# Split weights kept in scratch memory by the first tile and loaded through GpSimd's queue by the seven others

## The diff under test

The first tile still loads the raw weights, splits them, and also stores both parts, 512 KB for a block, to a scratch tensor `w_split` in HBM. The seven other tiles load the two parts of a block by one DMA of GpSimd's queue into the same single buffer, once TensorE is done with the block before. Their raw loads, their ScalarE copies and VectorE subtractions of weights are gone; the splits of the adapters stay. To make room for the new semaphores, the last stage waits for its loads and stores per tile instead of per block.

```diff
+        w_dram = nc.dram_tensor("w_split", [FC, 3, P, 2 * N], F32R, kind="Internal").ap()
...
-        w_hi, w_lo = zip(*[pair(f"w{q}", [P, N]) for q in ("gate", "up", "down")])
+        w_both = [sb(f"w{q}", [P, 2, N], F32R) for q in ("gate", "up", "down")]
+        w_hi, w_lo = zip(*[(w[:, 0, :], w[:, 1, :]) for w in w_both])
...
 # SyncE
+            def store_w(c, q):
+                sp.wait_ge(lo[("wg", "wu", "wd")[q]], c + 1)
+                sp.dma_start(w_dram.bitcast(F32)[c, q], w_both[q][:].rearrange("p h n -> p (h n)").bitcast(F32))\
+                    .then_inc(out_ws[q], 16)
...
-                    if step in ("gate", "up") and t.has_chunk(j + 3):
+                    if step in ("gate", "up", "down") and t is not None and t.first():
+                        store_w(j, ("gate", "up", "down").index(step))
+                    if step in ("gate", "up") and t.first() and j + 3 < FC:
                         load_w(t, j + 3, GATE if step == "gate" else UP, t.count(FC, j + 2))
...
                 if 1 <= q < TILES - 2:
+                    sp.wait_ge(out_y[(q - 1) % 3], 16 * KD * ((q - 1) // 3 + 1))
                     for m in outputs_of(q - 1):
-                        sp.wait_ge(out_y[y_slot(q - 1, m)], 16 * ((q - 1) // 3 + 1))
                         load_x1(q + 2, m)
...
 # GpSimd
+            def load_split(t, c, q):
+                if c == FC:
+                    t, c = t.next(), 0
+                if t.first():
+                    return
+                pool.wait_ge(pe[("gate", "up", "down")[q]], t.count(FC, c))
+                if t.k == 1 and c == 0:
+                    pool.wait_ge(out_ws[q], 16 * FC)
+                nc.gpsimd.dma_start(w_both[q][:].rearrange("p h n -> p (h n)"), w_dram[c, q]).then_inc(in_ws[q], 16)
...
+                    if step in ("gate", "up", "down") and t is not None and t.has_chunk(j + 1):
+                        load_split(t, j + 1, ("gate", "up", "down").index(step))
...
 # ScalarE, round_w
-                act.wait_ge(in_w[a][q], 16 * fill)
-                copy(w_hi[q][:], w_raw[:, a, q, :]).then_inc(hi[name], 1)
+                if t.first() and c < FC:
+                    act.wait_ge(in_w[a][q], 16 * fill)
+                    wait(act, out_ws[q], 16 * c)
+                    copy(w_hi[q][:], w_raw[:, a, q, :]).then_inc(hi[name], 1)
...
 # VectorE, rest_w
-                dve.wait_ge(hi[name], t.count(FC, c + 1))
-                minus(w_lo[q][:], w_raw[:, a, q, :], w_hi[q][:]).then_inc(lo[name], 1)
+                if t.first() and c < FC:
+                    dve.wait_ge(hi[name], c + 1)
+                    minus(w_lo[q][:], w_raw[:, a, q, :], w_hi[q][:]).then_inc(lo[name], 1)
...
 # TensorE
+            def weights_ready(t, c, q):
+                if t.first():
+                    ten.wait_ge(lo[("wg", "wu", "wd")[q]], c + 1)
+                else:
+                    ten.wait_ge(in_ws[q], 16 * (FC * (t.k - 1) + c + 1))
...
-                ten.wait_ge(lo[("wg", "wu")[q]], t.count(FC, c + 1))
+                weights_ready(t, c, q)
```

More of the change, by code:

```diff
@@ L300, in adaln_ffn_kernel @@
         p_d = bank[4:8]
+        in_ws = [sem(f"in_ws{q}") for q in range(3)]
+        out_ws = [sem(f"out_ws{q}") for q in range(3)]
         in_w = [[sem(f"in_w{a}{q}") for q in range(3)] for a in range(2)]
@@ L317, in adaln_ffn_kernel @@
         in_d = [sem(f"in_d{a}") for a in range(3)]
-        in_x1 = [sem(f"in_x1{a}") for a in range(3 * KD)]
-        out_y = [sem(f"out_y{a}") for a in range(3 * KD)]
+        in_x1 = [sem(f"in_x1{a}") for a in range(3)]
+        out_y = [sem(f"out_y{a}") for a in range(3)]
         pe = {q: sem("pe_" + q) for q in ("gate", "up", "down", "cond", "router", "turn", "probs", "expand", "h",
@@ L481, in load_x1 @@
                 sp.dma_start(y_places[b], x1_dram[bass.ds(order[q], 1), m].rearrange("o p n -> p (o n)"))\
-                    .then_inc(in_x1[b], 16)
+                    .then_inc(in_x1[q % 3], 16)
             def early_loads(j):
@@ L505, in serve @@
                             load_w(Tile(0, 0), 2, DOWN, 1)
-                        elif t.has_chunk(j + 3):
+                        elif t.first() and j + 3 < FC:
                             load_w(t, j + 3, DOWN, t.count(FC, j + 2))
@@ L606, in store_y @@
                     sp.dma_start(out[m * P:(m + 1) * P, order[q] * N:(order[q] + 1) * N], y_places[b])\
-                        .then_inc(out_y[b], 16)
+                        .then_inc(out_y[q % 3], 16)
             for w in ("bg", "bu"):
@@ L611, in _ @@
             sp.dma_start(assign_i, assignments.to_broadcast([CL, D])).then_inc(in_assign, 16)
-            for w in ("wg", "wu", "wd", "ad"):
-                sp.wait_ge(lo[w], FC * TILES)
+            sp.wait_ge(lo["ad"], FC * TILES)
             load_d(2)
@@ L631, in _ @@
                 if 1 <= q < TILES - 2:
+                    sp.wait_ge(out_y[(q - 1) % 3], 16 * KD * ((q - 1) // 3 + 1))
                     for m in outputs_of(q - 1):
-                        sp.wait_ge(out_y[y_slot(q - 1, m)], 16 * ((q - 1) // 3 + 1))
                         load_x1(q + 2, m)
-            for b in range(3 * KD):
-                sp.wait_ge(out_y[b], 16 * len([q for q in range(TILES) if b // KD == q % 3]))
+            for a in range(3):
+                sp.wait_ge(out_y[a], 16 * KD * len(range(a, TILES, 3)))
         @block.gpsimd
@@ L892, in add_bias @@
             def add_bias(q):
+                act.wait_ge(in_x1[q % 3], 16 * KD * (q // 3 + 1))
                 for m in outputs_of(q):
                     b = y_slot(q, m)
-                    act.wait_ge(in_x1[b], 16 * (q // 3 + 1))
                     nc.scalar.activation(y_places[b], y_places[b], ACT.Identity, bias=row_bias[:, m:m + 1])\
@@ L1252, in down @@
                 ten.wait_ge(lo["act"], t.count(FC, c + 1))
-                ten.wait_ge(lo["wd"], t.count(FC, c + 1))
+                weights_ready(t, c, DOWN)
                 if c == 0:
```

## What the kernel has to compute

```python
def _L1_cond_ref(x, W_gate, W_up, W_down, A_gate, B_gate, A_up, B_up, A_down, B_down, lora_indices, layer_idx):
    ...
    gate = lora_add(jnp.einsum('bnh,fh->bnf', x, W_gate), x, A_gate, B_gate)
    up = lora_add(jnp.einsum('bnh,fh->bnf', x, W_up), x, A_up, B_up)
    act = jax.nn.silu(gate) * up
    down = lora_add(jnp.einsum('bnf,hf->bnh', act, W_down), act, A_down, B_down)
    return down
...
x = x + _L0_ffn_ref(_L0_cond_ref(x, itok_B_0_30, L0_cond_weights), ...)
x = x + _L1_ffn_ref(_L1_cond_ref(x, ...), L1_ffn_weight, L1_ffn_bias, L1_ffn_centroids, L1_ffn_assignments)
```

## Baseline

| | before |
|---|---|
| time, median of 3 (us) | 1312.88 (1312.35 to 1313.87) |
| profiled execution: time, span (us) | 1313.97, 1312.2 |
| TensorE matmul busy | 1302.6 us, 99% |
| VectorE, ScalarE, GpSimd busy | 54%, 44%, 18% |
| DMA: moved, mean rate over the span | 177.86 MB, 136 GB/s |
| DMA: highest rate in one of 40 slices | 339 GB/s |
| share of 16 DMA engines' time, SyncE's queue, GpSimd's queue | 36.9%, 7.1% |
| mean granted TensorE clock | 0.995 of full speed |

### Profiler output for the unedited kernel

One profiled execution on the slowest core, in us unless ns is written; L12 is line 12 of the kernel. 1 busy time (PEld: TensorE's weight loads), 2 busy tenths in 40 slices (PEclk: granted clock), 3 DMA queues, 4 the chain that ended last, 5 costly groups with the idle time before them and its releaser, 6 DMA issues.

```text
span 1312.2 us, 20584 instructions
## 1 busy us (share of the span) xinstructions
PE 1302.6 (99%) x6885; PEld 1114.9 (85%) x6885; DVE 714.6 (54%) x1375; ACT 575.9 (44%) x1073; POOL 232.6 (18%) x255
## 2 busy tenths in 40 slices
PE   8999999999999999999999999999999999999998
PEld 6888888888888888888888888888888888888887
DVE  5656545664466455665456555664456544554453
ACT  3544434553354434553355434454254434443452
POOL 5123112221122211231121311221021101220000
PEclk7999999999999999999999999999999999999999
DMA  5554334543354434543354434534254433551494
GB/s 160 191 167 133 118 93 147 159 126 97 101 176 127 122 94 136 148 144 91 99 165 137 131 95 131 151 115 129 83 162 134 126 93 108 161 172 56 149 339 154
DMA packets 130950, 177.86 MB, mean 136 GB/s; under 512 B 50525, under 2 KB 67550, under 8 KB 128798
## 3 DMA queue, kind: packets, MB, share of 16 engines
q1 hardware_dynamic: 120094, 148.76, 36.9%
q0 software_dynamic: 10752, 27.80, 7.1%
HBM read 152.38 MB, written 24.12 MB: 134 GB/s over the span
## 4 chain that ended last, share of the span: by engine, by line
PE 98%; DMA 1%; DVE 1%; issue 0%; ACT 0%; POOL 0%; DVEq 0%; POOLq 0%
PE bank L1211 31%; PE bank L1212 31%; PE bank L1213 30%; PE bank L1228 1%; PE bank L1315 1%; PE bank L1229 1%; PE bank L1330 1%; PE bank L1317 1%; PE bank L1401 1%; DMA mixw<-cond_w,subj_row 1%; PE bank L1336 0%; PE bank L1341 0%; DVE da_lo L915 0%; ACT da_hi L736 0%; DMA subj_i<-subj_rows 0%
## 5 line engine op out<-in xcount | busy, mean ns | idle before, releaser
L667 POOL DMA_INDIRECT b_raw<-b_gu,lora_now x176 | 169.8, 965 | 920.4 <-DVE bup_lo L915 857.7
L1211 PE MATMUL bank<-act_hi,wdown_hi 128*128 128x512 f32 x352 | 141.7, 402 | 0.0
L1211 PE MATMUL bank<-x_hi,wgate_hi 128*128 128x512 f32 x352 | 139.6, 397 | 0.0
L1211 PE MATMUL bank<-x_hi,wup_hi 128*128 128x512 f32 x352 | 138.4, 393 | 0.0
L1212 PE MATMUL bank<-x_lo,wup_hi 128*128 128x512 f32 x352 | 137.7, 391 | 0.0
L1212 PE MATMUL bank<-act_lo,wdown_hi 128*128 128x512 f32 x352 | 137.7, 391 | 0.0
L1212 PE MATMUL bank<-x_lo,wgate_hi 128*128 128x512 f32 x352 | 137.7, 391 | 0.0
L1213 PE MATMUL bank<-act_hi,wdown_lo 128*128 128x512 f32 x352 | 137.4, 390 | 0.0
L1213 PE MATMUL bank<-x_hi,wgate_lo 128*128 128x512 f32 x352 | 137.3, 390 | 0.0
L1213 PE MATMUL bank<-x_hi,wup_lo 128*128 128x512 f32 x352 | 137.1, 390 | 0.0
L736 ACT ACTIVATE wup_hi<-w_raw 128x512 fp32r<-128x512 f32 x88 | 55.6, 632 | 167.7 <-PE bank L1213 167.7
(11 more groups left out here) (267 smaller groups left out, 3154.7 us busy)
## 6 DMA issues: line engine op xcount, KB each, us to landing
w_raw<-w SPq DMA_DIRECT2D x264, 256.0 KB, 2.7
ag_raw<-a_gu SPq DMA_DIRECT2D x128, 64.0 KB
d_raw<-x_cols SPq DMA_DIRECT2D x32, 256.0 KB, 4.9
x_scratch<-d_raw SPq DMA_DIRECT2D x32, 256.0 KB, 2.2
x_raw<-x_rows SPq DMA_DIRECT2D x30, 256.0 KB, 2.8
d_scratch<-d_raw SPq DMA_DIRECT2D x7, 1024.0 KB, 5.0
ad_raw<-a_dn SPq DMA_DIRECT2D x128, 48.0 KB, 1.8
ad_raw<-a_dn SPq DMA_DIRECT2D x128, 40.0 KB
```

Source lines behind the costliest of these rows:

```text
L667: nc.gpsimd.indirect_dma_start(b_raw[:, a, w, :], None, b_gu, bass.IndirectOffsetOnAxis(lora_now[:, rows.par, w:w + 1], 0), element_offset ...
L1211: nc.tensor.matmul(out, w[0], x[0], start=first, stop=False, skip_group_check=True)
```

## Expected

The prediction took TensorE to bound the kernel: removing splits gives back nothing, and one load stall of about 0.5 us at each of seven seams, 3 us in all, makes 1316 us, range 1311 to 1345.

## Timing with the edit

New time over old: 1.0797, so slower.

The changed kernel takes 1417.4 us (median of 4, 1416.47 to 1420.96) against 1313.38 us: a ratio of 1.0797, 95% interval 1.0784 to 1.0811, slower by 104 us.

A forecast was written before the change was run, and what follows sets the result against it.

The forecast's parts named there:

- TensorE bounds the kernel and the splits hide behind it: Whole kernel: matmuls in flight 1302.6 of 1312.2 us, so removing the splits of 231 blocks gives back nothing.
- 512 KB loads fit into the windows between two uses of a buffer: Split-block loads: 4.4 us each, against windows of about 7.8 or 7 us, narrowest 6.1 at the seam, 1.7 to spare.
- About 3 us of stalls, one at each of the seven seams between tiles: Seams between tiles: a late split load stalls about 0.5 us at each of seven, 3 us in all.
- The sum of what the change adds: Whole kernel: the change adds only a wait for loaded data, 3 us of stalls, giving 1316 us.
- The other side, 1309 us by relief of the queues: SyncE's, ScalarE's and VectorE's queues: all loads fit and fewer late waits give 1309 us; faster by over 0.2% had chance 0.1.

## Afterwards

### Why the prediction was wrong

The forecast was 1316 us in a range of 1311 to 1345; the kernel took 1417.4. The main cause of the 104 us is the order of SyncE's queue in the first tile. There each store of a split block was issued about one chunk later than the block was ready, behind a wait for the split of a block of another kind (gate, up or down); and that split could not start before its own buffer's store had landed. So the stores landed one after another, and TensorE waited for the splits. With only the stores moved up in that order the kernel took 1333.03 us, and with them issued by GpSimd's queue as well 1317.46 us.

- **That TensorE bounds the kernel and the splits hide behind it: right.** With 231 blocks no longer split, ScalarE is busy 458.8 us for 575.9 and VectorE 572.2 for 714.6, and no stretch became shorter: from the second tile's gate 1 to the end the kernel took 1110.77 us before and 1112.60 after.
- **That 512 KB loads fit into the windows between two uses of a buffer, the narrowest 6.1 us, in 4.4 us: right in all but two places.** They landed 3.9 us after issue at the median (3.4 to 7.5), estimated at 3.5, beside 0.53 to 0.57 us of GpSimd's work, estimated at 0.9. The Trainium skill, page "DMA: Bandwidth & Descriptors", section "Anatomy of one DMA — SWDGE (gpsimd) path", fits such a transfer with 2.0 us and its bytes at 436 GB/s, which makes an estimate of 3.2 us for 512 KB; the trace has 3.9 beside other traffic.
- **About 3 us of stalls, one at each of the seven seams between tiles: a small cost as forecast, place wrong.** (Seven stalls of 0.5 us would be 3.5 us.) 1.8 us were lost behind the first tile. TensorE waited for a split load twice, 0.9 and 1.2 us, both past 1262 us, in the last tile's feed-forward. Every kernel with the loads took 1.2 to 1.8 us longer behind the first tile than the kernel before; the two without them took 0.1 us less.
- **The sum of what the change adds: the failed step.** It reads "What it adds is a wait for data", and then prices the loads alone. The 33 stores of the first tile, and the new wait of ScalarE for them before it overwrites a buffer, have no term and are put at nothing without a reason. A store lands in 3.7 us at the median, well inside the 7 us that a block stays in use, so its length alone would not have shown the cost; its time of issue would. That term measured 101.3 us, the first tile's 252.85 us against 151.53 before. A kernel with the stores alone and no split load took 1420.08 us, which is all of it.
- **What kind of cost it is.** With 32 KB in each store instead of 512 KB the kernel still took 1382.98 us, at 99 GB/s in the first tile where the kernel before had 138. So it is mostly not the bytes but a chain of landings, splits and issues: a chunk went round in 19.7 to 25.2 us for 11.3. TensorE's granted clock was 0.84 in that tile, 1.00 before, and the same matmuls took 22 us more busy time. But the clock fell behind the standing, and up to 243.26 us no matmul was on the chain that set the time, so all but about 2 us of this (an estimate: half of the 3.74 us behind it, at a clock of 0.50) ran beside a wait that was longer anyway.
- **The other side, 1309 us by relief of the queues:** no run shows any such gain. No kernel here was faster than the one before the change.
- **Still open** is whether the change can be made to pay. With the stores issued early by GpSimd's queue, the best that was tried, it is 0.35% slower than before (ratio 1.0035, 1.0024 to 1.0047).

### What to carry to other kernels

A transfer that reads a buffer out gives the buffer's next writer a new wait, so its issue time is on the list of things to follow, not only its duration. Walk the issuing queue's program line by line: what does it wait for ahead of this DMA, and does that wait itself depend on the landing of an earlier DMA of the same queue? If so there is a ring, and its period is the sum of landings, splits and other issues in it. Issue a store right behind the wait that says its data is made, and where one queue is full of long issues, try an emptier one. And where an engine's clock falls while it stands, ask whether its work is on the chain at all before a share of the loss is put down to the clock.

### What the runs showed of the hardware

- Most of a store's landing time did not shrink with its bytes: 32 KB (256 bytes of each partition) landed in 2.3 us at the median, 512 KB in 3.8, in the same place of the same program.
- Four adapter loads, each with a value read for its address, kept SyncE's queue for 3.62 to 3.65 us in the chunk that was followed, and twelve for 12.67. A store whose block was split by 48.9 us was issued behind the twelve, at 56.80.
- Moving 33 stores that were already early in the order from SyncE's to GpSimd's queue took 15.6 us out, 1333.03 to 1317.46, and the DMA rate in the first tile rose from 227 to 248 GB/s. The Trainium skill, page "Trainium Kernel Development and Optimization", section "Key Constraints", states that the queues share the 16 DMA engines and that several issuers save only the sequencer's issue time. The runs do not speak against it: the bytes and the 16 engines were the same, and what went is time of SyncE's queue. A store's issue took 0.43 us there at the median and up to 1.55, and other issues stood ahead of it. Here that queue was on the chain that TensorE waited for, so the saving was not small.
- At 248 GB/s in a tile, with the DMA engines busy at 0.73, TensorE lost 2.4 us in 154; the 33 raw loads of 256 KB landed in 5.3 us at the median, against 2.9 for the same loads in the changed kernel.
